# Conditioned residual on one core: merged loads and stores, zero fill on VectorE and GpSimd, weight placement on ScalarE

## What was changed

The loads become six: turns 0 to 3 one each, turns 4 and 5 together, turns 6 and 7 together. The stores of turns 2 and 3 become one, and SyncE no longer waits for a load before the first store. The zeros of w_diag are written by memsets, one half on VectorE as its first instruction, the other on GpSimd after the pieces and ahead of the gather. ScalarE places both halves of w_diag in turns 0 to 3, VectorE none. TensorE waits for the zeros and the placement by semaphores, and for x only where a load begins.

```diff
+    LOADS = [(0, 0), (1, 1), (2, 2), (3, 3), (4, 5), (6, 7)]
+    STORES = [(0, 0), (1, 1), (2, 3), (4, 4), (5, 5), (6, 6)]
...
-        x_loaded = [semaphore(f"x_loaded{turn}") for turn in range(TURNS)]
+        x_loaded = {first: semaphore(f"x_loaded{first}") for first, _ in LOADS}
...
-            for turn in range(TURNS):
-                sp.dma_start(x_sb[:, pairs_of(turn), :], x[:, pairs_of(turn), :]).then_inc(x_loaded[turn], 16)
-
-            sp.wait_ge(x_loaded[LAST - 1], 16)
-            for turn in range(LAST):
-                sp.wait_ge(moved_by_act, turn + 1)
-                sp.wait_ge(moved_by_dve, turn + 1)
-                sp.dma_start(out[:, pairs_of(turn), :], y_sb[:, pairs_of(turn), :]).then_inc(stored, 16)
+            for first, last in LOADS:
+                pairs = pairs_of(first, last)
+                sp.dma_start(x_sb[:, pairs, :], x[:, pairs, :]).then_inc(x_loaded[first], 16)
+            for first, last in STORES:
+                sp.wait_ge(moved_by_act, last + 1)
+                sp.wait_ge(moved_by_dve, last + 1)
+                pairs = pairs_of(first, last)
+                sp.dma_start(out[:, pairs, :], y_sb[:, pairs, :]).then_inc(stored, 16)
...
-            act.wait_ge(zero_set, 1)
-            for h in range(PAIR):
-                nc.scalar.copy(w_diag[halves(h), :, (1 - h) * D:(2 - h) * D],
-                               zero[halves(h), :].unsqueeze(2).to_broadcast([C, PAIRS - 4 * TILED, D]))
-            act.wait_ge(w_ready, 1)
             for turn in range(TURNS):
                 if turn < TILED:
-                    nc.scalar.copy(w_diag[halves(0), pairs_of(turn), 0:D],
-                                   w_all[halves(0), :, pairs_of(TILED + turn)].rearrange("p d n -> p n d"))
+                    later = slice(4 * turn, 4 * turn + 4)
+                    act.wait_ge(w_ready, 1)
+                    for h in range(PAIR):
+                        nc.scalar.copy(w_diag[halves(h), later, h * D:(h + 1) * D],
+                                       w_all[halves(h), :, pairs_of(TILED + turn, TILED + turn)].rearrange("p d n -> p n d")
+                                       ).then_inc(w_placed, 1)
...
+            pool.wait_ge(pieces_set, 2 * (P // Q))
+            nc.gpsimd.memset(w_diag[halves(1), :, 0:D], 0.0).then_inc(w_zeroed, 1)
             pool.wait_ge(rows_known, 1)
...
-                pe.wait_ge(x_loaded[turn], 16)
-
+                if turn in x_loaded:
+                    pe.wait_ge(x_loaded[turn], 16)
...
+                if turn == TILED:
+                    pe.wait_ge(w_zeroed, 2)
+                if turn >= TILED:
+                    pe.wait_ge(w_placed, PAIR * (turn - TILED + 1))
...
-            nc.vector.memset(zero[:, :], 0.0).then_inc(zero_set, 1)
+            nc.vector.memset(w_diag[halves(0), :, D:PAIR * D], 0.0).then_inc(w_zeroed, 1)
...
-            dve.wait_ge(pieces_set, 2 * (P // Q))
             dve.wait_ge(w_gathered, 16)
...
-            dve.wait_ge(w_ready, 1)
             for turn in range(LAST):
-                if turn < TILED:
-                    nc.vector.tensor_copy(w_diag[halves(1), pairs_of(turn), D:PAIR * D],
-                                          w_all[halves(1), :, pairs_of(TILED + turn)].rearrange("p d n -> p n d"))
                 dve.wait_ge(multiplied, turn + 1)
```

More of the change, by code:

```diff
@@ L45, in conditioned_residual_kernel @@
         one = sbuf("one", [1, 1], fp32)
-        zero = sbuf("zero", [P, 1], fp32)
         piece = sbuf("piece", [P, K], fp32)
@@ L56, in conditioned_residual_kernel @@
                    for s in range(SETS)]
-        x_loaded = [semaphore(f"x_loaded{turn}") for turn in range(TURNS)]
+        x_loaded = {first: semaphore(f"x_loaded{first}") for first, _ in LOADS}
         condition_loaded = semaphore("condition_loaded")
         one_set = semaphore("one_set")
-        zero_set = semaphore("zero_set")
         rows_along = semaphore("rows_along")
@@ L68, in conditioned_residual_kernel @@
         w_ready = semaphore("w_ready")
+        w_zeroed = semaphore("w_zeroed")
+        w_placed = semaphore("w_placed")
         multiplied = semaphore("multiplied")
@@ L76, in halves, with pairs_of @@
             return slice(h * C, (h + 1) * C)
-        def pairs_of(turn):
-            return slice(4 * turn, 4 * turn + 4)
+        def pairs_of(first, last):
+            return slice(4 * first, 4 * last + 4)
         def round_of(turn, j):
```

2 lines of the change are left out of this document (1 added, 1 removed).

## What the kernel has to compute

```python
def reference(x, itok_B_1_198, L0_cond_weights):     # x (64, 64, 512), weights (200, 64, 64), float32
    w = L0_cond_weights[itok_B_1_198]
    return x + jnp.einsum('bct,bcd->bdt', x, w)
```

## The kernel as it stood

| | before |
|---|---|
| time, median of 3 runs | 47.42 us (47.17 to 47.65) |
| the profiled execution: its own time, its span | 47.17 us, 45.3 us |
| TensorE matmuls busy | 24.1 us (53%) x98 |
| VectorE, ScalarE, GpSimd busy | 14.8 us, 13.9 us, 1.6 us |
| moved by DMA | 17.83 MB in 2594 packets, mean 394 GB/s |
| ScalarE, zeros into w_diag (64x1024) | x2, 1042 ns each |
| ScalarE, VectorE placing 64x256 of w_diag | x4 each, 636 ns and 395 ns |
| load of x, 1024 KB, issue to landing | x8, 4.6 / 14.1 / 20.9 us (min, median, max) |
| store of y, 1024 KB, issue to landing | x7, 5.0 / 6.7 / 8.2 us |

### Profiler output for the unedited kernel

One profiled execution on the slowest core, in us unless ns is written; L12 is line 12 of the kernel. 1 busy time (PEld: TensorE's weight loads), 2 busy tenths in 40 slices (PEclk: granted clock), 3 DMA queues, 4 the chain that ended last, 5 costly groups with the idle time before them and its releaser, 6 DMA issues.

```text
span 45.3 us, 305 instructions
## 1 busy us (share of the span) xinstructions
PE 24.1 (53%) x98; PEld 10.0 (22%) x98; DVE 14.8 (33%) x24; ACT 13.9 (31%) x16; POOL 1.6 (4%) x9
## 2 busy tenths in 40 slices
PE   0040000000000099999999999999999999700000
PEld 0040000000000042233454335445344344000000
DVE  1310000000039930067599960280280286140000
ACT  0899100000000050067589840260260265130000
POOL 4009000000000000000000000000000000000000
PEclk9999999999999999999999999999999999999997
DMA  0589999999999999999999999999999999999990
GB/s 0 109 333 434 413 427 427 442 405 434 449 413 427 434 420 427 427 420 427 427 420 427 427 427 420 427 427 420 434 449 391 449 434 413 427 434 384 431 395 22
DMA packets 2594, 17.83 MB, mean 394 GB/s; under 512 B 290, under 2 KB 290, under 8 KB 546
## 3 DMA queue, kind: packets, MB, share of 16 engines
q1 hardware_dynamic: 2448, 16.78, 88.9%
q0 software_dynamic: 144, 1.05, 5.5%
q10 hardware_dynamic: 2, 0.00, 0.0%
HBM read 9.44 MB, written 8.39 MB: 394 GB/s over the span
## 4 chain that ended last, share of the span: by engine, by line
PE 52%; DMA 21%; DVE 7%; issue 5%; POOL 1%; POOLq 1%; DVEq 0%
PE product L148 31%; DMA gathered<-weights,table_row 21%; PE product L152 21%; DVE w_all L179 5%; DVE y_sb L192 2%; POOL piece L124 1%; DVE gathered L176 1%; POOLq L33 1%; DVEq L173 0%; POOLq L201 0%
## 5 line engine op out<-in xcount | busy, mean ns | idle before, releaser
L152 PE MATMUL product<-x_sb,w_all 64*64 64x512 f32 x64 | 9.6, 760 | 12.9 <-DVE w_all L179 12.9
L148 PE MATMUL product<-x_sb,w_diag 128*128 128x512 f32 x32 | 14.0, 595 | 0.0
L188 DVE COPY y_sb<-product 128x1024 f32<-128x1024 f32 x7 | 8.6, 1225 | 11.1 <-PE product L148 6.8
L114 ACT COPY y_sb<-product 128x1024 f32<-128x1024 f32 x7 | 7.1, 1013 | 11.8 <-PE product L148 7.4
L148 PEld LDWEIGHTS product<-x_sb,w_diag 128*128 128x128 f32 x32 | 6.0, 190 | 7.9 <-issue 7.9
L152 PEld LDWEIGHTS product<-x_sb,w_all 64*64 64x64 f32 x64 | 3.5, 209 | 18.3 <-DVE w_all L179 13.0
L110 ACT COPY w_diag<-w_all 64x256 f32<-64x256 f32 x4 | 2.5, 636 | 11.2 <-DVE w_all L179 11.2
L176 DVE TENSOR_TENSOR gathered<-gathered,piece 128x64 f32<-128x64 f32 x1 | 0.3, 270 | 10.0 <-DMA gathered<-weights,table_row 10.0
L179 DVE STREAM_TRANSPOSE w_all<-gathered 128x2048 f32<-128x2048 f32 x1 | 2.3, 2311 | 0.0
L105 ACT COPY w_diag<-zero 64x1024 f32<-64x1024 f32 x2 | 2.1, 1042 | 0.0
L192 DVE COPY y_sb<-product 128x512 f32<-128x512 f32 x2 | 1.4, 692 | 1.5 <-PE product L148 1.5
(11 more groups left out here) (5 smaller groups left out, 0.5 us busy)
## 6 DMA issues: line engine op xcount, KB each, us to landing
x_sb<-x SPq DMA_DIRECT2D x8, 1024.0 KB, 14.1
out<-y_sb SPq DMA_DIRECT2D x7, 1024.0 KB, 6.7
out<-y_sb SPq DMA_DIRECT2D x2, 512.0 KB, 4.9
condition<-conditions ACTq DMA_DIRECT2D x1, 0.2 KB
gathered<-weights,table_row POOLq DMA_INDIRECT x1, 9.7
```

The costliest lines, as they stand in the source:

```text
L114: nc.scalar.copy(y_sb[:, 4 * turn:4 * turn + 2, :], product[turn % SETS][0][:, :, :]).then_inc(moved_by_act, 1)
L148: product_of = nc.tensor.matmul(product[turn % SETS][j][:, g, :], w_diag[:, n - 4 * TILED, :], x_sb[:, n, :], start=True, stop=True)
L152: product_of = nc.tensor.matmul(product[turn % SETS][h][halves(g), j, :], w_all[halves(h), :, n], x_sb[halves(h), n, :], start=True, stop= ...
L188: nc.vector.tensor_copy(y_sb[:, 4 * turn + 2:4 * turn + 4, :], product[turn % SETS][1][:, :, :]).then_inc(moved_by_dve, 1)
```

## Forecast, written ahead of the run

The prediction took the kernel to be bound by its transfers, 17.83 MB at about 427 GB/s being 41.8 us of the 45.3 us span. It summed 47.42 + 0.1 - 0.1 to 47.4 us, range 47.0 to 48.1.

## Measured

Slower: a run takes 0.69% more time than it did.

| | before | after |
|---|---|---|
| time, median of 22 runs each | 47.36 us | 47.93 us |
| ratio | | 1.0069, 95% interval 1.0043 to 1.0096 |
| the profiled execution: its own time, its span | 47.17 us, 45.3 us | 47.52 us, 45.6 us |
| packets, mean GB/s | 2594, 394 | 2162, 391 |

The kernel became 0.7% slower, some 0.3 us. (The ratio leaves out disturbed runs and the medians do not, so the medians lie further apart.) The profiled execution has the same 0.3 us in its span, so its trace can be asked where they went.

What follows compares the result with a forecast made beforehand.

Steps and rivals of the forecast that it cites:

- the prediction's first: Whole kernel: the change moves the same bytes, so only engines running dry or the two ends can help or hurt.
- Gather later by 0.5 us: At the start: memsets issue the gather 0.2 to 0.8 us after 3.42; 0.5 us taken for it and TensorE's work behind.
- The tail absorbs the late gather: At the end: the last store's landing of about 4.7 us holds some 1.4 us of queue, which hides the shift.
- The merged store: In the middle: store of turns 2 and 3 issued near 28.1 us, with no gap or one of a few tenths.
- Fewer transfers, worth 0 to 0.2 us: Whole kernel: three fewer transfers gain 0 to 0.2 us against the losses.

## Looking back

### Why the prediction came out wrong

The prediction was 47.4 us and no change; measured were 47.93 us and 0.7% slower, inside the range of 47.0 to 48.1 but clear of no change.

**The main cause, as the two profiles show it: the first store is issued too early, beside loads that are still under way.** The change dropped the wait for the load of turn 6 ahead of the first store. In the changed kernel the first store went out at 21.8 us in place of 22.7, the throughput between 23 and 25 us was 320 GB/s in place of 418 with the DMA engines busy for 0.97 of the time, and the last load landed at 25.5 us in place of 25.2. From there to the landing of the last store both kernels took 19.7 us, so in the two profiles these 0.3 us are the whole difference. That the missing wait slows the loads is shown by the kernel before without that wait and nothing else: first store at 20.9 us, last load at 26.3 us, the kernel 2.5% slower (1.020 to 1.031). In the changed kernel itself, with nothing added but a hold of the first store until 24.1 us, the last load landed at 25.1 us. And the kernel before with the merged loads and the merged store, but with its first store held until 22.2 us, had its last load at 25.2 us and took 1.004 times the time before (1.000 to 1.009).

**The step that failed** is the prediction's first: that the change "moves the same bytes, so it can only help or hurt by letting the engines run dry, or at the two ends". The same bytes can take longer while the engines are busy. In the kernel before without the wait they were busy for 0.97 of the time between 23 and 25 us and moved 250 GB/s in place of 418. The removed wait had no term in the sum at all. The DMA throughput of the kernel before, some 427 GB/s for loads and stores alike, could not warn of it: only one load of 1 MB was left when its first store was issued.

**Gather later by 0.5 us: mis-sized.** It was issued 1.19 us later (4.61 against 3.42 us), where 0.2 to 0.8 had been allowed for. VectorE's memset of 0.91 us moved the start of row_along (the two small VectorE operations that lead to the table rows) by 0.39 us, inside the 0 to 0.5 us expected. The rest is row_along itself, 1.06 us in place of 0.28: its two operations took 1027 and 953 ns beside GpSimd's memset of 955 ns. With that memset moved behind the gather, row_along took 0.28 us again. The Trainium skill (SBUF — State Buffer, section "SBUF: two separate sides") says that VectorE, in a mode that uses both of its ports or with two inputs in SBUF, and GpSimd need the same pair of ports, and that whichever starts first holds it for a whole instruction while the other is blocked. The trace agrees in that both operations ended within 0.1 us of the memset's end; on the order it does not, for the first of them is recorded as starting 0.03 us ahead of the memset and was long all the same.

**The tail absorbs the late gather: right in kind, but the slack sits at another store and is smaller.** The prediction put 1.4 us of slack at the last store, from an estimated 3.3 us for one with nothing ahead of it. But the store that runs out of slack first is the 1 MB store of turn 6. It landed 5.1 us after its issue in the kernel before, and a 1 MB store took 3.9 us with its queues nearly empty, so the slack is some 1.2 us. In the changed kernel this store landed 4.5 us after its issue, so it still waited some 0.6 us in the queue, and in this profile the gather did not set the end. But there is no reserve left. With zero fill and placement alone that store was issued 1.55 us later than before and landed after 3.9 us, and the kernel was 0.9% slower (0.4 to 1.5). Its profile shows only about 0.1 us of that between the landings of the first load and of the last store. The whole shift at the store, 1.55 us, is that of the gather's landing (14.63 against 13.08 us), so the placement by ScalarE adds nothing at that point.

**The two losses do not add.** Without the wait but with the gather on time the first store went out at 20.8 to 20.9 us, and the loads took 1.1 us longer than before with eight loads and 0.6 us longer with the merged ones. In the changed kernel the late gather holds back the multiplies and so the first store, to 21.8 us, and the loads lost 0.3 us. Undoing one part of the change could bare another: with eight loads again it was 1.3% slower, where the queues ran dry ahead of the merged store of turns 2 and 3, issued at 29.2 us (221 GB/s between 29 and 30 us).

**The merged store: right, and near its limit.** In the changed kernel it was issued at 28.6 us, half a microsecond behind the estimate of 28.1, and no gap opened, as predicted. ScalarE's eviction of turn 3 started at 27.58 us, 2.1 us later than before, where 1.5 us had been estimated. Of that, 0.8 us were there at turn 0 already (20.47 against 19.63 us), behind the late gather. The other 1.3 us came over the next three turns: ScalarE needs 2.37 us a turn now (two placements, 1.30 us, and an eviction, 1.01 us) and works without a pause, so it falls behind from turn to turn.

**Fewer transfers, worth 0 to 0.2 us:** nothing of it is seen; with the merged transfers, the first store held and the gather on time the ratio was 1.004 (1.000 to 1.009).

**Open:** why an early store slows the loads. The runs show only when: with the first store 16.4 us or less behind the landing of the first load the loads lost 0.3 to 1.1 us, from 16.8 us on at most 0.1 us. Nor is the moment all of it: without the wait the merged loads lost less (0.6 us) than eight single ones (1.1 us). Whether the memory, the queues or the order of reads and writes does it was not tried. Nor was the changed kernel run with its first store at 22.7 us: the hold that was tried let it go at 24.1 us, brought the last load back to 25.1 us, and lost more by empty queues (74 GB/s between 24 and 25 us, ratio 1.020). How much of the 0.7% the late gather has in the timed runs is thus not settled: with the fill and the placement alone, and so with the late gather, the kernel was 0.9% slower (0.4 to 1.5), and only the profile says that it was hidden in the changed kernel.

### What to carry to other kernels

In a kernel bound by its transfers, a wait that keeps the first store back until the loads are nearly done can be worth more than an earlier store: look at when the last load lands, and hold the store by as much as keeps the queue from running dry and no more. A DMA share near 1 with fewer GB/s means packets that take longer, a DMA share that falls with the GB/s an empty queue; they call for opposite edits. Read the share over a stretch of several packets. Before a fill with zeros goes to VectorE or GpSimd, see whether that engine is on the way to the first transfer that everything waits for: here the two fills of 0.91 and 0.95 us put off the gather by 1.2 us.

### What the runs showed of the hardware

- Loads and stores in one queue were not neutral to each other: a store issued 4.3 us before the loads should end (20.9 against 25.2 us) made them end 1.1 us later, at a DMA share that stayed near 1 (0.97) while the throughput was 250 in place of 418 GB/s.
- A 1 MB store into nearly empty queues landed 3.9 us after its issue (twice, the store held until 24.1 us and that of turn 6 with zero fill and placement alone).
- Larger loads slowed a transfer in another queue. With 2 MB loads (16 KB a partition) beside the 1 MB gather it took 12.1 us to land, with 1 MB loads (8 KB) 9.6 to 10.2 us, and the kernel was 5.2% slower (4.5 to 5.9). The Trainium skill (DMA: Bandwidth & Descriptors, section "Queues, rings and completion order") says that an engine changes between queues only at packet boundaries; the direction agrees, but neither the share of each queue was measured, nor whether the row or the size of the transfer does it.
- GpSimd issued the gather 0.28 us behind its releaser in the kernel before and 0.29 us behind when the large memset stood ahead of it, but 0.87 us behind when that memset stood behind it (in both kernels built so). Why was not tried.
- VectorE and GpSimd filled 64x1024 f32 in nearly the same time, 912 and 955 ns.
